# Batch 3's attention without interleaved dispatches, batch 2's choice taken later, rows kept in place, and the last norm split in 3 and 1

**Profile.** How to read it: one execution, slowest core, us unless ns; L and a number is a source line. 1 busy time by engine, 2 the same in 40 slices (tenths; PEclk the granted TensorE clock), 3 DMA queues, 4 the chain that set the end, 5 groups by cost and what they waited for, 6 DMA issues and landing times.

```text
span 263.1 us, 7666 instructions
## 1 busy us (share of the span) xinstructions
PE 243.1 (92%) x3160; PEld 207.0 (79%) x3160; DVE 182.0 (69%) x401; ACT 128.5 (49%) x243; POOL 79.9 (30%) x99
## 2 busy tenths in 40 slices
PE   6899889999999999999999999999868797989995
PEld 5799578998887998887899888777545586976662
DVE  4657725787758687857877976978896443766764
ACT  2453544355545536554454646587455322763331
POOL 4942401224511133621021593474593000000000
PEclk9999999999999999999999999999999999999999
DMA  6923969630059540037501714906999600002222
GB/s 194 351 40 101 302 178 176 200 115 2 0 122 192 170 141 23 1 76 173 75 2 22 301 24 121 181 4 129 189 194 219 230 5 2 5 0 64 89 92 81
DMA packets 35895, 30.17 MB, mean 115 GB/s; under 512 B 21286, under 2 KB 31766, under 8 KB 35862
## 3 DMA queue, kind: packets, MB, share of 16 engines
q1 hardware_dynamic: 33718, 29.41, 45.4%
q10 hardware_dynamic: 2144, 0.29, 0.7%
HBM read 23.28 MB, written 4.35 MB: 105 GB/s over the span
## 4 chain that ended last, share of the span: by engine, by line
PE 78%; DVE 10%; issue 3%; ACT 3%; DMA 3%; POOL 1%; SPq 1%; ACTq 0%; POOLq 0%
PE bank L378 22%; PE bank L368 19%; PE bank L699 6%; PE bank L472 5%; PE bank L454 4%; PE bank L731 4%; PE bank L535 3%; PE bank L680 3%; DVE xn L1026 2%; PE bank L504 2%; PE bank L625 2%; PE bank L486 2%; PE bank L509 1%; PE bank L506 1%; DMA k_bd<-kT 1%
## 5 line engine op out<-in xcount | busy, mean ns | idle before, releaser
L1367 POOL TENSOR_TENSOR score<-score,row_max 128x512 f32<-128x512 f32 x16 | 16.8, 1052 | 69.9 <-DVE row_max L1055 69.9
L1001 DVE TENSOR_TENSOR xT_low<-bank,xT_high 128x512 fp32r<-128x512 f32 x32 | 20.6, 686 | 15.9 <-ACT xT_high L782 15.7
L782 ACT CAST xT_high<-bank 128x512 fp32r<-128x512 f32 x32 | 17.4, 595 | 12.3 <-PE bank L368 12.3
L942 ACT COPY dispT<-bank 128x512 f32<-128x512 f32 x30 | 16.0, 598 | 7.7 <-PE bank L626 7.5
L803 ACT COPY h<-bank 128x256 f32<-128x256 f32 x16 | 6.0, 374 | 25.2 <-DVE stat L1011 25.2
L368 PE MATMUL bank<-ident,x_sb 128*128 128x128 f32 x128 | 17.1, 276 | 0.5 <-ACT f_biasT L778 0.4
L1317 DVE COPY mixed<-bank 128x512 f32<-128x512 f32 x16 | 11.1, 692 | 8.5 <-PE bank L368 8.5
L778 ACT COPY mixed<-bank 128x512 f32<-128x512 f32 x16 | 9.4, 586 | 15.4 <-PE bank L368 15.4
L454 PE MATMUL bank<-k_bd,q_eo 128*32 128x128 f32 x512 | 16.1, 274 | 0.9 <-DMA k_bd<-kT 0.9
L368 PE MATMUL bank<-ident,interT_a 128*128 128x128 f32 x64 | 15.6, 285 | 0.9 <-DVE interT_b L751 0.9
L699 PE MATMUL bank<-inner_bd,f_sb 64*128 64x128 f32 x256 | 15.5, 275 | 0.7 <-issue 0.7
(11 more groups left out here) (158 smaller groups left out, 644.3 us busy)
## 6 DMA issues: line engine op xcount, KB each, us to landing
x_sb<-x SPq DMA_DIRECT2D x16, 512.0 KB, 5.5
f_sb<-L_ffn_f SPq DMA_DIRECT2D x16, 256.0 KB, 10.2
v_bd<-v_scratch SPq DMA_DIRECT2D x16, 136.0 KB, 4.2
k_bd<-kT SPq DMA_DIRECT2D x16, 128.0 KB, 3.0
v_scratch<-v_sb SPq DMA_DIRECT2D x8, 256.0 KB, 2.2
f_early<-L_ffn_f SPq DMA_DIRECT2D x4, 512.0 KB, 5.4
f_late<-L_ffn_f SPq DMA_DIRECT2D x4, 512.0 KB, 6.7
out<-y_sb SPq DMA_DIRECT2D x16, 128.0 KB, 1.7
```

The costliest lines, as they stand in the source:

```text
L782: nc.scalar.copy(dst, bank[i][:, :]).then_inc(high_done[i] if done is None else done, 1)
L942: nc.scalar.copy(dispT[:, half, :, 4 * t:4 * t + 4], bank[k].rearrange("p (c e) -> p e c", c=4)).then_inc(copied[k], 1)
L1001: nc.vector.tensor_tensor(dst, bank[i][:, :], high_part.bitcast(F32), ALU.subtract).then_inc(copied[i], 1)
L1367: nc.gpsimd.tensor_tensor(rows, rows, row_max[:, t, :].unsqueeze(2).broadcast_to([P, 16, KEYS]), ALU.subtract).then_inc(shifted, 1)
```

**Starting point.**

- median of 3 runs: 264.53 us (263.89 to 266.59)
- profiled execution: 264.95 us, span 263.1 us
- TensorE busy: 243.1 us, 92%
- VectorE busy: 182.0 us, 69%
- ScalarE busy: 128.5 us, 49%
- GpSimd busy: 79.9 us, 30%
- granted TensorE clock: 1.00 of full speed in every slice

**Task.**

```python
h = einsum('bhid,oi,od->bho', x, weighted_sum, weight)       # x: (4, 512, 256, 4), h: (4, 512, 256)
h = h + attention(layernorm(h))                              # 16 heads of 16, a window of 13 neighbours, softmax, projection
xn = layernorm(h)
grouped = xn.reshape(B, 16, 32, 256)                         # groups of 32 tokens
logits = einsum('bgtd,des->bgtes', grouped, controller)      # 32 x 4 = 128 expert slots
logits = logits + tie                                        # 0 to 1e-6 over the 32 tokens
perm = (logits == max(logits, over the tokens))              # each slot chooses a token
dispatched = einsum('bgtd,bgtes->bgesd', grouped, perm)
inner = relu(einsum('bgesd,desf->bgesf', dispatched, f1) + bias)
out = einsum('bgesd,bgtes->bgtd', einsum('bgesf,esfd->bgesd', inner, f2), perm)
h = h + out
```

**Change tried.** In the attention of batch 3 only `dispatch(0)` is left; dispatches 1 to 6 stand behind it, 7 to 11 behind batch 3's `route`. Attention's transposes and projections alternate between two PSUM banks each. Batch 2's `route` product goes behind all scores of batch 3, and its ties, maximum and pick on VectorE go behind the last norm. The spread choice has four slots instead of two (`perm_more` beside `perm_bd`, in the place of `h2`), its first four tiles are spread ahead of batch 3's attention, and the fifth is spread on GpSimd. `residual` writes to `h` and `second_norm` to `xn2` directly, where ScalarE copied from `h2` and `xn` before. The last norm takes the statistics of three tiles first and those of the fourth alone.

```diff
         h1 = place("h1", TILES, C)
-        h2 = place("h2", TILES, C)
+        perm_more = place("perm_more", 2, 4, P, dt=F32R)
         xn = place("xn", TILES, C)
...
+        L2 -= 1
+        XN_TURN = (PREP[0] + L01 + 4, PREP[1] + L01 + 4)
+        END0, END1, END2, END3 = XN_TURN[0] + 1, XN_TURN[1] + 1, L2 + 3, L3 + 2
+
+        def last_att(t):
+            return (0, PREP[0] + L01 + 2 + t // 2) if t % 2 else (2, L2 + t // 2)
+
+        def last_proj(t):
+            return (1, PREP[1] + L01 + 2 + t // 2) if t % 2 else (4, LW + 2 + t // 2)
+
+        def spread(t):
+            return (perm_bd if t % 4 < 2 else perm_more)[:, t % 2, :, :]
 
         def dispatch_bank(t, half):
-
-            return (6 if t < ALONE or t % 2 else 4) + half
-
-        def dispatch_job(t):
-            if t < ALONE:
-                return LW + t
-            return LW + ALONE + (t - ALONE) // 2 if t % 2 else LW + 2 + (t - ALONE) // 2
-
-        ENDW = [LW + 2 + (NT - ALONE) // 2] * 2 + [LW + ALONE + (NT - ALONE) // 2] * 2
+            return (6 if t % 2 or t == 0 else 4) + half
+
+        def dispatch_job(t, half):
+            if t % 2 or t == 0:
+                return LW + (t + 1) // 2
+            return LW + (2 if half else 4) + t // 2 - 1
+
+        ENDW = [dispatch_job(NT - 2, half) + 1 for half in range(2)] + [dispatch_job(NT - 1, half) + 1 for half in range(2)]
         MIX0 = [END0, END1, END2, END3, ENDW[0] + 2, ENDW[1] + 2, ENDW[2], ENDW[3]]
...
             def turn_perms(b, i, job):
 
-                pe.wait_ge(copied[2], jobs_in(b)[1] + 9)
+                if b < 2:
+                    pe.wait_ge(copied[2], jobs_in(b)[1] + 9)
+                else:
+                    pe.wait_ge(copied[3], L3 + 1)
                 turn4(i, job, [permT[:, t * P:(t + 1) * P] for t in range(4 * b, 4 * b + 4)])
...
-                turn_xn(b, ja + 3 if b < 2 else L01 - 1, xn2_ready)
-                scores(b + 1, jw + 2, (0, 1,))
-                route(b, after(PREP, ja + 4 if b < 2 else L01), j2 + 8)
+                turn_xn2(b, after(PREP, ja + 3 if b < 2 else L01 - 1))
+                scores(b + 1, jw + 2, (0, 1))
+                if b < 2:
+                    route(b, after(PREP, ja + 4), 2, j2 + 8)
                 scores(b + 1, jw + 2, (2,))
             scores(3, LW - 1, (3,))
+            route(2, after(PREP, L01), 3, L3)
 
             def dispatch(t):
                 pe.wait_ge(perm_made, t + 1)
                 pe.wait_ge(cur_ready, t + 1)
                 for half in range(2):
                     k = dispatch_bank(t, half)
-                    room(k, dispatch_job(t))
+                    room(k, dispatch_job(t, half))
                     cols = slice(half * P, (half + 1) * P)
 
-                    nc.tensor.matmul(bank[k][:, :], x_cur_high[:, t % 4, cols], perm_bd[:, t % 2, :, :], start=True, stop=False)
-                    nc.tensor.matmul(bank[k][:, :], x_cur_low[:, t % 4, cols], perm_bd[:, t % 2, :, :],
+                    nc.tensor.matmul(bank[k][:, :], x_cur_high[:, t % 4, cols], spread(t), start=True, stop=False)
+                    nc.tensor.matmul(bank[k][:, :], x_cur_low[:, t % 4, cols], spread(t),
                                      start=False, stop=True).then_inc(filled[k], 1)
 
...
             turn_probs(3, 0, L01)
+            turn_probs(3, 1, L01)
             dispatch(0)
-            turn_probs(3, 1, L01)
             last_values(0)
-            dispatch(1)
             turn_probs(3, 2, L01)
             last_values(1)
             turn_probs(3, 3, L01)
             last_values(2)
-            turn_att(3, 0, L2)
+            turn_att(3, 0, *last_att(0))
+            last_values(3)
+            turn_att(3, 1, *last_att(1))
+            out_proj(3, 0, last_att(0), *last_proj(0))
+            turn_att(3, 2, *last_att(2))
+            out_proj(3, 1, last_att(1), *last_proj(1))
+            turn_att(3, 3, *last_att(3))
+            out_proj(3, 2, last_att(2), *last_proj(2))
+            out_proj(3, 3, last_att(3), *last_proj(3))
+            dispatch(1)
             dispatch(2)
-            last_values(3)
-            out_proj(3, 0, L2, L3)
-            turn_att(3, 1, L2)
             dispatch(3)
-            turn_perms(2, 0, PREP[0] + L01 + 2)
-            out_proj(3, 1, L2, L3)
-            turn_att(3, 2, L2)
+            turn_xn2(3, XN_TURN)
             dispatch(4)
-            out_proj(3, 2, L2, L3)
-            turn_att(3, 3, L2)
             dispatch(5)
-            out_proj(3, 3, L2, L3)
+            turn_perms(2, 2, L2 + 2)
             dispatch(6)
-            dispatch(7)
-            dispatch(8)
-            pe.wait_ge(xn2_ready, 4 * BATCH)
-            for i in range(2):
-                turn4(i, XN_TURN[i], [xn2[:, t, i * P:(i + 1) * P] for t in range(NT - TILES, NT)])
-            dispatch(9)
-            route(3, after(XN_TURN, 1), L2 + 4)
-            dispatch(10)
-            dispatch(11)
-            pe.wait_ge(copied[2], L2 + 5)
+            route(3, after(XN_TURN, 1), 3, L3 + 1)
+            for t in range(7, 12):
+                dispatch(t)
+            pe.wait_ge(copied[3], L3 + 2)
...
-                nc.scalar.copy(batch_of(xn2, b), xn[:, :, :]).then_inc(xn2_kept, 1)
-                nc.scalar.copy(batch_of(h, b), h2[:, :, :]).then_inc(h2_kept, 1)
...
             exps(3, 0)
+            exps(3, 1)
             last_probs(0)
-            exps(3, 1)
+            exps(3, 2)
+            last_probs(1)
+            exps(3, 3)
+            last_evens(0)
+            last_probs(2)
+            last_evens(1)
+            last_probs(3)
+            last_evens(2)
+            att_high(0, *last_att(0), None)
+            last_evens(3)
+            att_high(1, *last_att(1), None)
+            att_high(2, *last_att(2), last_proj(0))
+            att_high(3, *last_att(3), last_proj(1))
             act.wait_ge(filled[7], LW)
             for part in range(2):
                 act.wait_ge(v_written[part], 16 * BATCH)
-            take_dispatched(0)
-            exps(3, 2)
-            last_probs(1)
-            last_evens(0)
-            exps(3, 3)
-            last_probs(2)
-            last_evens(1)
-            take_dispatched(1)
-            last_probs(3)
-            last_evens(2)
-            att_high(3, 0, L2, L3)
-            take_dispatched(2)
-            last_evens(3)
-            att_high(3, 1, L2, L3)
-            take_dispatched(3)
-            keep_perms(2, 0, PREP[0] + L01 + 2)
-            att_high(3, 2, L2, L3)
-            take_dispatched(4)
-            att_high(3, 3, L2, L3)
-            for t in range(5, 9):
+            for t in range(3):
                 take_dispatched(t)
             for i in range(2):
                 high(i, XN_TURN[i], xnT_high[:, i, :])
-            for t in range(9, NT):
+            take_dispatched(3)
+            take_dispatched(4)
+            keep_perms(2, 2, L2 + 2)
+            for t in range(5, NT):
...
-            def residual(b, t, j3):
-                row = h2[:, t, :] if b is not BATCH - 1 else h[:, 4 * b + t, :]
-                dve.wait_ge(filled[3], j3 + t + 1)
+                                        ALU.subtract).then_inc(copied[i], 1)
+
+            def residual(b, t, k, job):
+                row = h[:, 4 * b + t, :]
+                dve.wait_ge(filled[k], job + 1)
                 dve.wait_ge(h_biased, 4 * b + t + 1)
-                nc.vector.tensor_tensor(row, bank[3][:, 0:C], tile_of(h, 4 * b + t), ALU.add).then_inc(copied[3], 1)
-                dve.wait_ge(copied[3], j3 + t + 1)
+                nc.vector.tensor_tensor(row, bank[k][:, 0:C], row, ALU.add).then_inc(copied[k], 1)
+                dve.wait_ge(copied[k], job + 1)
                 nc.vector.bn_stats(stat2[:, t, :], row).then_inc(stat2_done, 1)
 
...
             def spread_perm(t):
 
                 b, i = t // TILES, (t // TILES) % 2
                 if t < NT - TILES:
-                    dve.wait_ge(copied[i], PREP[i] + (PERM_TURN if b < 2 else L01 + 2) + 1)
+                    dve.wait_ge(copied[i if b < 2 else 2], PREP[i] + PERM_TURN + 1 if b < 2 else L2 + 3)
                     rows = perm_rows(b)
                 else:
                     dve.wait_ge(perm_turned, 1)
                     rows = bank[0]
-                if t >= 2:
-                    dve.wait_ge(filled[dispatch_bank(t - 2, 1)], dispatch_job(t - 2) + 1)
+                if t >= 4:
+                    dve.wait_ge(filled[dispatch_bank(t - 4, 1)], dispatch_job(t - 4, 1) + 1)
                 row = rows[:, (t % TILES) * P:(t % TILES + 1) * P]
-                made = nc.vector.tensor_tensor(perm_bd[:, t % 2, :, :], row.unsqueeze(1).broadcast_to([P, 4, P]),
+                made = nc.vector.tensor_tensor(spread(t), row.unsqueeze(1).broadcast_to([P, 4, P]),
                                                quarter[:, :].unsqueeze(2).broadcast_to([P, 4, P]), ALU.mult)
                 made.then_inc(perm_made, 1)
...
             def second_norm(b):
-                if b is not BATCH - 1:
```

(217 more changed lines are left out.)

33 lines of the change are left out of this document (6 added, 27 removed).

**Outcome.** Change in run time: -1.2%.

The changed kernel takes 261.15 us in the median of 20 runs (259.9 to 263.7), against 264.38 us of the kernel before in 20 runs beside it. The ratio is 0.9876, with a 95% interval from 0.9855 to 0.9898: 1.2% faster, 3.2 us. The profiled execution took 261.29 us with a span of 259.5 us, where the one before had 264.95 and 263.1 us.

The account below looks back on a forecast made before the run. VectorE, nearly full, was taken to bound batch 3's attention: statistics 182.2, norm 184.6, pick 192.9, transpose 196.4, last copy 202.8 us against 206.6, a gain of 3.8 us; predicted 260.8 us, range 258.4 to 263.8.

Parts of the forecast that it names:

- a gain of 3.8 us up to the start of the experts: End of the last copy of selected rows, ahead of the experts: forecast at 202.8 us against 206.6 us before.
- Statistics at 182.2 us: End of batch 3's attention: its last statistics were put at 182.2 us, 6.3 us earlier than 188.48 us.
- 5.5 us of VectorE work: Batch 3's attention: moving five spreads, batch 2's maximum, pick and tie addition, and eight dispatches was said to free 5.5 us.
- eight of nine dispatches: TensorE in batch 3's attention: eight of the nine dispatches between its stages were said to move behind the statistics.
- Batch 2's tie addition leaves the score maxima: VectorE at batch 3's score maxima: batch 2's tie addition moves away, counted within the 5.5 us freed.
- The last norm, done at 184.6 us: Behind the statistics: aggregation and addition 0.6 us, power 1.41 us and one row tile 0.4 us remain, ending at 184.6 us.
- The moved work comes back behind the attention: VectorE behind the norm: four spreads, two choices and the low parts must precede batch 3's choice, 8.3 us.
- The pick at 192.9 us: Batch 3's pick on VectorE: 8.3 us of work after the norm's 184.6 us end it at 192.9 us; before, 200.2 us.
- From batch 3's pick to its transpose: TensorE behind the pick: still owes dispatches 7 to 11 at 0.94 us, so 3.5 us pass, transpose at 196.4 us.
- From that transpose to the last copy of selected rows: Last stretch before the experts: nothing changes, 6.4 us as before, ending at 202.8 us.
- The early batches bring nothing: Batches ahead of batch 3's attention: ScalarE has slack there, so the dropped row copies bring nothing.

**Why the prediction was right, and where its reasoning was not.**

Predicted were 260.8 us and a gain of 3.8 us up to the start of the experts; measured were 261.15 us, and 3.9 us in the profile.

- **The main cause.** The 6.0 us by which batch 3's last statistics come earlier (182.52 against 188.48 us) come mostly from taking foreign work out of its attention, on TensorE with ScalarE and on VectorE; the split norm adds to them. Put back together (two of the five dispatches moved out, with the copies of three tiles on ScalarE; five spreads and batch 2's choice on VectorE), that work took the stretch from the last score maximum to the last statistics from 12.2 to 16.4 us, of the 17.5 us that it had before the change. One part at a time cost 1.8, 2.0 and 1.0 us there. The kernel with all three took 266.55 us, a ratio of 1.004 to the kernel before, partly by a lower clock behind the attention; its one execution at a mean granted clock of 0.998 took 264.70 us. What the other 1.1 us of the stretch are is open: the three other dispatches, GpSimd's row splits between its attention steps and the second PSUM bank of transposes and projections were not put back. In the kernel before, the last two projections waited 0.6 us in all for their bank.
- **Statistics at 182.2 us: near by luck, wrong in its reason.** The prediction took VectorE for the limit of the attention, said that the move frees 5.5 us of VectorE work, and put the statistics 6.3 us earlier; the 0.8 us above 5.5 have no term. That step failed. It rested on VectorE's 4.86 of 5 us busy from 170 to 175 us; from 175 to 180 us VectorE was busy for 3.54 us and TensorE for 5.00 us. In this stretch the chain that ended last, in the kernel before, has none of the five spreads on it but three dispatches, 3.0 us in all. Its rows are start us, us, what; L625 is the first matmul of a dispatch:

```profile
172.50 0.43 PE bank L625
...
177.04 0.23 PE bank L625
...
180.12 0.23 PE bank L625
```

  Put back on VectorE, five spreads and batch 2's choice (the 5.5 us of the prediction's count) cost 2.0 and 1.0 us, since part of them ran where TensorE was the chain or fell into VectorE's waits for ScalarE. Two dispatches put back on TensorE, with three tiles' copies on ScalarE and VectorE's list untouched, cost 1.8 us of the stretch, a cost for which the sum had no term. The prediction also counted eight of nine dispatches as leaving the attention; six stood between its stages, and five left. One term that was too large stood for another that was missing. What the dispatches alone would bring, taken out of the kernel before with its spreads left in place, was not run.
- **Batch 2's tie addition leaves the score maxima: right.** From the first maximum's end to the last one's it took 4.56 us before and takes 3.96 us now, 0.6 us less; VectorE's addition had taken 0.69 us.
- **The last norm, done at 184.6 us: measured 184.31 us.** The prediction put 2.4 us between the statistics and the last row; it was 1.8 us, against 4.6 us before. It kept the old power's 1.41 us; with one column the power took 0.65 us. With the norm in one piece again the kernel took 263.27 us, a ratio of 0.996 against 0.988, and the rows came 4.2 us behind the statistics. Of the 2.4 us between the two, 1.4 us are the later start, and 1.0 us the prediction did not name: four row tiles take 2.47 us while GpSimd splits rows and 1.46 us beside the one-column power and one copy.
- **The moved work comes back behind the attention: right.** From the last statistics to the last copy of selected rows it was 18.1 us before and is 20.2 us now, and that although the norm in it got 2.8 us shorter. So 2.0 + 2.8, about 4.9 us, came back.
- **The pick at 192.9 us: measured 192.86 us, but VectorE is not its only limit.** The prediction summed VectorE's list, with four spreads at 0.7 us each; they took 3.4 us instead of 2.8 us, which the earlier end of the norm made up for. With batch 2's choice taken out of that list again, 2.1 us less, the tail stayed at 20.2 us: VectorE waited twice for 1.0 us, for the transposed choice and for batch 3's product. The dispatches ahead of the product, fed by GpSimd's splits and emptied by ScalarE's copies, are as long.
- **From batch 3's pick to its transpose: 3.5 us forecast, as dispatches that TensorE still owes; 3.9 us measured.** It is not a queue of ready dispatches. TensorE was done with tile 8 at 192.50 us and waited 1.0 us for the spread of tile 9; then it ran three dispatches.
- **From that transpose to the last copy of selected rows: 6.4 us forecast, as before; 5.9 us measured.** On the chain the transposes take 0.45 instead of 0.67 us and the last four dispatches with what stands between them 3.98 instead of 4.23 us. Before, VectorE's last two spreads waited 0.78 and 0.23 us for dispatches, as there were two slots; with four they do not. The slots were not put back alone.
- **The early batches bring nothing: no gain seen.** Batch 3's first scores reach VectorE 0.08 us earlier than before. The row copies that ScalarE lost weren't put back alone.
- **From 3.9 us in the trace to 3.2 us in the medians.** The span shrank by 3.6 us: TensorE's gap inside the first expert round, for which the trace gives no releaser, was 1.83 us instead of 1.31 us, and 0.2 us more were gained further on. The rest lies within the scatter of single executions (259.9 to 263.7 us).

**What to carry to other kernels.**

Before a gain is read from one engine's busy share, follow the chain through the whole stretch: here VectorE was the fullest engine for 5 us, and TensorE was the chain for most of the attention. Work that fills the waits of a latency chain costs little only where another engine is the chain and its own engine has waits. Here two fillers on VectorE cost about half of their own length, two dispatches nearly all of the 1.9 us that they took of TensorE, and the costs nearly added up. When the chain's end releases a long tail, take the fillers behind it, then look at which engine sets the tail. Take out a suspect's work before blaming it: an engine that is busy all the way can have an equal neighbour, and then less work on it buys only waiting.

**What was not expected of the hardware.**

In these traces VectorE is slower beside GpSimd's row splits. The four tiles of the norm (128x256, fp32, SBUF to SBUF) took 1.46 us where GpSimd did the one-column power and one copy meanwhile, and 2.47 us beside the row splits; in the kernel before, 2.50 us. One spread of a choice took 0.68 to 1.20 us in the same list:

```profile
186.88 0.68 DVE L1102 TENSOR_TENSOR perm_more<-h,quarter 128x512 fp32r<-128x512 f32 x1
...
188.68 1.20 DVE L1102 TENSOR_TENSOR perm_more<-h,quarter 128x512 fp32r<-128x512 f32 x1
```

GpSimd's low parts took 0.73 to 1.26 us. The Trainium skill, "Advanced Engine Details and Errata", section "VectorE Performance Modes", says that VectorE's second SBUF port is shared with GpSimd and that the two can block each other, and "GPSIMD Engine Reference", section "Specifications", counts VectorE instructions with two SBUF inputs among those that contend, as the spread is one; the longer durations beside GpSimd's work here agree.

TensorE's granted clock changed when the fillers moved. In the changed kernel dispatches 1 to 3 stand between the attention and the norm's transposes, TensorE waited 0.7 us there, and the granted clock was 1.00 throughout the profile. With two of these dispatches moved back between the attention stages TensorE stood idle for 2.4 us before the norm's transposes; the granted clock, 0.85 in the mean of the 2 us of that wait, was 0.50 behind it, its level of 1.2 GHz, and a dispatch matmul took 0.43 us instead of 0.23 us until about 192 us, 6 us later. With the norm in one piece it waited 2.5 us at the same place and that profile kept its clock (0.999 in the mean), so the length of that wait alone does not decide it; what does was left open. The changed kernel is not free of it either: in three of its 20 executions the mean granted clock was 0.993, and they took 263.70, 263.02 and 261.77 us.
